# An audio tower on one core: another order for Silus, relu, bias addition and decay rows, decay transfers by halves, and a dt product of four moving columns

## The edit

On TensorE the transpose of the decay rows moves from before the first z projection to after the transposes of x. On ScalarE the second x Silu and the first z Silu move forward, around the Silus of B and C; relu moves ahead of them, and staging and the copy of the decays come after them. On GpSimd the bias addition moves ahead of the decays, the product of dt with A moves to VectorE, and two scatters (units v) are split around the second gate. The decays' first rows are stored as soon as they are copied, with a semaphore for each half, and each half is loaded once its own stores are done. The dt product moves only the four dt columns of the weights in place of 128.

```diff
                 def decays_out(b):
-                    sp.wait_ge(S.cum_ready, b + 1)
+                    sp.wait_ge(S.dect_copied, b + 1)
                     for n in range(2):
                         later(sp, db_here[n], 32 * (b - 1))
                     for n in range(2):
                         sp.dma_start(dec_rows_of[b % 2, n, 0:8, :], dec_st[b % 2][8 * n:8 * n + 8, 0, :])\
-                            .then_inc(S.dec_stored, 16)
+                            .then_inc(dec_stored[n], 16)
+                    sp.wait_ge(S.cum_ready, b + 1)
+                    for n in range(2):
                         sp.dma_start(dec_rows_of[b % 2, n, 8:12, :], dec_st[b % 2][8 * n + 4:8 * n + 8, 1, :])\
-                            .then_inc(S.dec_stored, 16)
+                            .then_inc(dec_stored[n], 16)
 
                 def decays_in(b):
-                    sp.wait_ge(S.dec_stored, 64 * (b + 1))
                     for n in range(2):
+                        sp.wait_ge(dec_stored[n], 32 * (b + 1))
                         later(sp, S.m_ready, 2 * (b - 1) + n + 1)
...
@@ def windows(n), TensorE
                         pe.wait_ge(S.tanh_done, n)
+                        later(pe, S.dect_copied, n - 1)
...
@@ def dt_projection(b, t), TensorE
-                        last = product(psum[0:CH, 1, 128 * j:128 * j + 128],
+                        last = product(psum[0:CH, 1, NH * j:NH * j + NH],
                                        [v[:, j // 2, t0:t0 + CH] for v in hnT2[b % 2]],
-                                       [v[:, 516:644] for v in w_in2], True, True)
+                                       [v[:, 640:644] for v in w_in2], True, True)
...
@@ TensorE's step
-                    if b is not None: dec_rows(b, a); projection(b, 2, None); x_rows(b)
+                    if b is not None: projection(b, 2, None); x_rows(b); dec_rows(b, a)
...
@@ ScalarE: dec_copy(b), and its step
-                    later(act, S.dec_stored, 64 * (b - 1))
+                    later(act, dec_stored[0], 32 * (b - 1))
+                    later(act, dec_stored[1], 32 * (b - 1))
...
-                    if d is not None: hhT_copy(d); stage(d)
-                    if b is not None: bc_silu(b)
+                    if d is not None: hhT_copy(d)
                     if a is not None: relu(a)
+                    if b is not None: silu(b, 1); bc_silu(b); silu(b, 2)
+                    if d is not None: stage(d)
                     if b is not None: dec_copy(b)
-                    if b is not None: silu(b, 1)
                     if c is not None: square(c, 0)
-                    if b is not None: silu(b, 2)
                     if d is not None: shared_silu(d)
...
@@ GpSimd: decay_of(b), and its step
-                    link(pool, S.pool_link, nc.gpsimd.tensor_tensor(
-                        dA, dt[b % 2], a_neg[:, :, :].rearrange("p j h -> p (j h)"), ALU.mult))
...
                     if v is not None and v < UNITS - 5: scatter(v, (2,))
+                    if a is not None: add_bias(a)
                     if b is not None: decay_of(b)
-                    if a is not None: add_bias(a)
                     if c is not None: gate(c, 0)
-                    if v is not None and v < UNITS - 5: scatter(v, (3,))
                     if a is not None: rstd_of(a)
+                    if v is not None and v < UNITS - 5: scatter(v, (3,), (0,))
                     if c is not None: gate(c, 1)
+                    if v is not None and v < UNITS - 5: scatter(v, (3,), (1,))
...
@@ VectorE: dt_first(b) reads the four columns; the end of dt_rest(b)
-                    V.scalar_tensor_tensor(dt[b % 2], uu, 0.0, tt, ALU.max, ALU.add)\
+                    own(V.scalar_tensor_tensor(dt[b % 2], uu, 0.0, tt, ALU.max, ALU.add))
+                    if b == 0:
+                        dve.wait_ge(S.a_ready, 1)
+                    V.tensor_tensor(dA, dt[b % 2], a_neg[:, :, :].rearrange("p j h -> p (j h)"), ALU.mult)\
                         .then_inc(S.dt_ready, 1)
```

More of the change, by code:

```diff
@@ L454, in audio_tower @@
                  "stats_ready rstd_ready hn_ready hnT_psum hnT_ready pd_ready dtu_ready ip_ready ip_used "
-                 "bc_psum bc_begun bc_used bct_ready nab_ready exp_ready dt_ready dec_ready px_ready xd_ready g_ready dect_psum dect_copied cum_ready dec_stored db_here0 db_here1 scan_done "
+                 "bc_psum bc_begun bc_used bct_ready nab_ready exp_ready dt_ready dec_ready px_ready xd_ready g_ready dect_psum dect_copied cum_ready dec_stored0 dec_stored1 db_here0 db_here1 scan_done "
                  "m_ready y_psum t_ready yg_ready sq_ready sq_summed po_ready pr_ready ms_ready rr_ready "
-                 "po_used dve_link pool_link "
+                 "po_used dve_link pool_link a_ready "
                  "spare_filled st_zeroed ve8_ready rs8_ready xst_ready hhT_psum hhT_ready lg_psum "
@@ L465, in audio_tower @@
         db_here = (S.db_here0, S.db_here1)
+        dec_stored = (S.dec_stored0, S.dec_stored1)
         scattered = [sem(f"scattered{q}") for q in range(NXS)]
@@ L1315, in _ @@
                                                    ALU.mult, ALU.add)
-                link(pool, S.pool_link, last)
+                last.then_inc(S.a_ready, 1)
                 pool.wait_ge(ld_bias, 16)
@@ L1371, in rs8_of, with scatter @@
                         .then_inc(S.rs8_ready, 1)
-                def scatter(u, js):
+                def scatter(u, js, ks=(0, 1)):
                     g = group_of(u)
@@ L1380, in scatter @@
                     for j in js:
-                        for k in range(2):
+                        for k in ks:
                             col = 8 * (u - GROUPS[g][0]) + 2 * j + k
@@ L1477, in dt_first @@
                     ins = V.tensor_tensor(uu.rearrange("p (j h) -> p j h", h=NH),
-                                          psum[0:CH, 1, :].rearrange("p (j n) -> p j n", n=128)
-                                          [:, :, 124:128],
+                                          psum[0:CH, 1, 0:4 * NH].rearrange("p (j h) -> p j h", h=NH),
                                           dtb[:, :].unsqueeze(1).broadcast_to([CH, 4, NH]), ALU.add)
```

## The program it belongs to

```
h = tokens(x)                 # 9-tap convolution of 32 x 256 x 64, scaled by window norms, tanh, + bias, relu
h = h + mamba2(layernorm(h))  # 32 sequences of 248 tokens, width 128
h = h + experts(layernorm(h)) # 16 experts, 2 chosen, shared part, then a feed-forward layer

# inside mamba2:
zxbcdt = x @ in_proj_w                       # 256 z, 256 x, 128 B and C, 4 dt: 644 columns
xBC    = silu(causal_conv(xBC, 4 taps) + conv_b)
dt     = softplus(dt + dt_bias)              # 4 heads
decay  = exp(dt * -exp(A_log))
h_t    = decay_t * h_(t-1) + (dt_t * x_t) B_t ;  y_t = h_t C_t     # by chunks of 124 tokens
y      = (y + D_skip * x) * silu(z), normalized by its root mean square, @ out_proj_w
```

## Baseline

| | |
|---|---|
| median of 3 runs | 1006.86 us (1005.67 to 1007.0) |
| profiled execution, its own time | 1006.43 us |
| its span | 1004.6 us |
| mean granted TensorE clock | 0.925 of full speed |
| busy: TensorE | 884.3 us (88%) |
| busy: VectorE | 705.7 us (70%) |
| busy: GpSimd | 632.8 us (63%) |
| busy: ScalarE | 505.6 us (50%) |
| chain that ended last | PE 51%, POOL 19%, DVE 13%, issue 10%, ACT 3%, DMA 2% |

### Its profile

How to read it: one execution, slowest core, us unless ns; L and a number is a source line. 1 busy time by engine, 2 the same in 40 slices (tenths; PEclk the granted TensorE clock), 3 DMA queues, 4 the chain that set the end, 5 groups by cost and what they waited for, 6 DMA issues and landing times.

```text
span 1004.6 us, 22015 instructions
## 1 busy us (share of the span) xinstructions
PE 884.3 (88%) x6084; PEld 763.7 (76%) x6085; DVE 705.7 (70%) x2051; ACT 505.6 (50%) x1291; POOL 632.8 (63%) x633
## 2 busy tenths in 40 slices
PE   3889999889888998899876479999999999579998
PEld 2667778668766877677664379999999999568887
DVE  4478888787777867787678455665665555599993
ACT  3444556545454445444532335555555555465663
POOL 5446557787778777886776776545555545366561
PEclk8779999999998989998896679999999999779999
DMA  8322222202321222112219512332222222224332
GB/s 179 96 70 72 70 71 81 76 27 86 86 76 51 62 86 76 49 54 76 76 58 296 175 51 81 84 85 67 68 64 56 62 68 61 60 81 120 95 100 52
DMA packets 77686, 82.90 MB, mean 83 GB/s; under 512 B 20832, under 2 KB 63131, under 8 KB 77616
## 3 DMA queue, kind: packets, MB, share of 16 engines
q1 hardware_dynamic: 69072, 65.69, 24.5%
q0 software_dynamic: 8544, 16.34, 5.0%
HBM read 59.24 MB, written 24.00 MB: 83 GB/s over the span
## 4 chain that ended last, share of the span: by engine, by line
PE 51%; POOL 19%; DVE 13%; issue 10%; ACT 3%; DMA 2%; SPq 1%; DVEq 0%; POOLq 0%; ACTq 0%
PE psum L986 13%; PE psum L971 13%; POOL x_slots L1383 5%; DVE arena L1881 4%; PE psum L873 4%; POOL arena L1331 3%; POOL arena L1359 3%; PE psum L891 3%; PE psum L668 3%; POOL rs L1366 2%; PE psum L669 2%; PE psum L670 2%; PE psum L777 2%; PE psum L816 2%; DVE arena L1886 2%
## 5 line engine op out<-in xcount | busy, mean ns | idle before, releaser
L1215 ACT ACTIVATE arena<-psum,arena 128x128 f32<-128x128 f32 x556 | 158.5, 368 | 128.9 <-PE psum L971 128.9
L1417 POOL DMA_INDIRECT y_tokens<-arena x139 | 139.5, 1004 | 129.3 <-DVE arena L1831 98.3
L971 PE MATMUL psum<-arena 128*128 128x128 f32 x1112 | 150.0, 279 | 6.0 <-DVE arena L1824 3.3
L986 PE MATMUL psum<-arena 128*128 x1112 | 154.2, 282 | 0.4 <-DVE arena L1831 0.4
L1383 POOL DMA_INDIRECT x_slots<-arena,idx x128 | 131.7, 1029 | 33.0 <-issue 32.7
L971 PEld LDWEIGHTS psum<-arena 128*128 128x128 f32 x1112 | 137.9, 195 | 7.0 <-issue 4.0
L986 PEld LDWEIGHTS psum<-arena 128*128 128x128 f32 x1112 | 136.5, 193 | 5.7 <-issue 0.8
L1818 DVE COPY arena<-arena 128x644 f32 x139 | 78.0, 561 | 73.0 <-issue 57.8
L1824 DVE TENSOR_SCALAR arena<-psum,lng,lnb 128x128 f32<-128x128 f32 x139 | 56.9, 409 | 41.4 <-PE psum L980 40.7
L1526 DVE TENSOR_TENSOR_SCAN arena<-arena 124x992 f32<-124x992 f32 x32 | 70.9, 2216 | 4.1 <-DMA arena<-dec_rows_of 4.0
L1353 POOL TENSOR_TENSOR arena<-arena 128x496 f32<-128x496 f32 x32 | 39.5, 1235 | 50.5 <-DVE arena L1555 50.5
(11 more groups left out here) (283 smaller groups left out, 2209.1 us busy)
## 6 DMA issues: line engine op xcount, KB each, us to landing
arena<-dec_rows_of SPq DMA_DIRECT2D x32, 651.0 KB
arena<-x_slots SPq DMA_DIRECT2D x139, 64.5 KB
arena<-y_tokens SPq DMA_DIRECT2D x16, 448.0 KB
arena<-in_x SPq DMA_DIRECT2D x16, 256.0 KB, 2.9
out_tokens<-arena SPq DMA_DIRECT2D x16, 224.0 KB
arena<-dec_rows_of SPq DMA_DIRECT2D x32, 69.8 KB
y_tokens<-arena POOLq DMA_INDIRECT x139
x_slots<-zero_src SPq DMA_DIRECT2D x33, 64.5 KB, 3.3
```

Source lines behind the costliest of these rows:

```text
L971: last = nc.tensor.matmul(psum[:, 2 + b.q % 2, k * 128:(k + 1) * 128], w1_blk[b.q % 4][:, k * 128:(k + 1) * 128], hT[b.q % 2], start=True, ...
L986: last = nc.tensor.matmul(psum[:, 4 + c.q % 2, 0:F], EHT[c.q % 2][:, k * 128:(k + 1) * 128], w2[:, ds(at + k * F, F)], start=(k == 0), sto ...
L1215: last = nc.scalar.activation(EHT[t.q % 2][:, k * 128:(k + 1) * 128], psum[:, 2 + t.q % 2, k * 128:(k + 1) * 128], ACT.Silu, bias=w1_blk[t ...
L1417: nc.gpsimd.indirect_dma_start(out=y_tokens, out_offset=bass.IndirectOffsetOnAxis(ap=xb[t.q][:, F:F + 1].bitcast(i32), axis=0), in_=YO[t.q ...
```

## Expected

For the first half of the span TensorE sets the pace, not alone: busy 30.06 us of a step of about 33.5 us. The sum was given as 1007 - 34 - 1.5 + 5 = 978 us, range 967 to 992.

## Measured

New time over old: 0.9606, so faster.

The changed kernel took 967.02 us (median of 4 runs, 962.74 to 970.18) where the kernel before took 1006.49 us in the same runs: a ratio of 0.9606, 95% interval 0.9565 to 0.9647, or 39.5 us less. The forecast was 978 us, 29 us less; the measured time lies on the lower edge of its range. The profiled execution took 970.18 us, its span is 968.4 us.

A forecast was written before the change was run, and what follows sets the result against it.

The forecast's parts named there:

- The waits go: TensorE's waits at the transposes of x (26.2 us) and of the decays (7.7 us) go, up to 33.9 us.
- Relu was to begin 4.1 us earlier: On ScalarE, with the bias addition ahead of both decay operations, relu can begin about 4.1 us earlier, the Silu close behind.
- Something comes back at the transposes of h: TensorE's wait for ScalarE there, 18.7 us, may grow 0.3 to 0.6 us in each of 12 steps: 4 to 7 us.
- A little clock may be gained: TensorE's granted clock may rise a little, since the steps ran at 0.95; no time was put on it.
- The narrower dt product takes 1 to 2 us off: On TensorE, twelve matmuls already start 0.11 us apart, seemingly bound by weight loads; 1 to 2 us gained in all.
- The rival: Decay loads land after VectorE wants to scan, 2 us or more in each of 16 steps: about 1012 us; slower 0.04.
- 1.34 us a step off GpSimd: Of GpSimd's 26.45 us busy time a step, 1.34 us, the product, moves to VectorE.

## Afterwards

### Why the prediction had the mechanism right and the size and two terms wrong

The main cause of the 39.5 us: in each step from the seventh on, TensorE waited at the transposes of x for the second x Silu, because that Silu was held on ScalarE from two sides, by relu, which waits for the bias addition on GpSimd, and by the copy of the decays, which waits for their power and transpose. Putting the bias addition ahead of the decays and the new orders of TensorE and ScalarE in together, with nothing else of the change, took away both holds and brought 1006.57 us to 968.09 us. One alone gave 1009.49 us (bias addition first) and 997.13 us (orders of TensorE and ScalarE).

What failed in the forecast is its prices: the 34 us for the waits left out the slower work at half clock that came with them, the 5 us that were to come back did not, and the narrower dt product, counted as 1.5 us of gain, cost 11.

**The waits go: right.** The forecast was that the waits at the transposes of x and at that of the decays, 26.2 and 7.7 us, would go. They fell to 0.5 and 2.0 us (0.6 and 4.7 us with the dt product back at 128 columns, where TensorE is not at half clock ahead of them). The forecast explained it by the bias addition and, for the decays, by their transposes coming later, and left the price of one part alone open; the runs show that the bias order without the other two orders moves the wait, to 33.7 us at the transpose of the decays. Relu was to begin 4.1 us earlier. Counted from the end of the scatter ahead, it began 5.66 us behind it before and 2.67 us after, 3.0 us earlier, since the bias addition, now right behind the scatter, took 2.37 us there where it had taken 1.27 us.

**Something comes back at the transposes of h: wrong.** This term, 4 to 7 us more at the wait for ScalarE that stood at 18.7 us, was an estimate whose 0.3 to 0.6 us a step had no row behind it. In the kernel after, the wait is 13.8 us, and 17.0 us with the dt product back at 128 columns, where no late step has a fall of the clock. In the two of the last ten steps without a fall of the clock it is 0.30 and 0.94 us, what it was before (0.3 and 0.93 us); in the others it is gone, since TensorE, at half clock just ahead, comes there later. The chain that it waits for, over VectorE, GpSimd and ScalarE, starts at TensorE's own row sums, so both ends of that stretch shift together when a wait elsewhere in the step goes.

**A little clock may be gained: the right sign, but not in the sum, far too small, and hidden by another part.** This is the term that was missing. Before, a fall to half clock came in each late step, in the wait of 2.1 us or at most 1.4 us behind it. In this timeline of the kernel before and this one of the kernel after, the same four matmuls of the shared layer follow the transposes of x:

```profile
189.35 1.65 PE L777 MATMUL psum<-ident,arena 128*124 128x128 f32 x8 [2.10 <-ACT arena L1105]
190.80 2.99 PE L873 MATMUL psum<-arena,w_s 128*128 128x496 f32 x4
```

```profile
279.20 1.03 PE L781 MATMUL psum<-ident,arena 128*124 128x128 f32 x8
...
280.18 1.83 PE L877 MATMUL psum<-arena,w_s 128*128 128x496 f32 x4
```

Behind the wait they took 2.99 us, without it 1.83. So each late step lost, beside its 3.4 to 3.5 us of idle time, 1.6 to 3.0 us to slower work (busy 28.77 and 29.65 us in steps at 0.95 and 30.16 at 0.90, against 27.20 and 27.75 us at 1.00). With the whole change and a dt product of 128 columns the ten late steps took 284.12 us in place of 331.92: 25.7 us of idle time and 22.1 us of busy time. The Trainium skill says on its page TensorE: Matmul & The Clock Gate, section What's actually happening, that the gate goes by how busy the engine has been recently; the falls at these waits agree with it. The falls of the changed kernel do not follow from the busy time that the trace shows (30.15 us of 30.15 in a step at a mean clock of 0.89), and there the measurement decides. In the kernels whose waits in these steps were at most 1.24 us each, though up to 2.2 us in sum, and whose dt product had 128 columns, the clock stayed at 1.00; in the two that have one part of the orders each, with a wait of 1.75 to 2.75 us in every late step, it fell in every one.

**The narrower dt product takes 1 to 2 us off: wrong, it costs 11 us.** Its twelve matmuls start 0.108 us apart at 4 columns and 0.111 us at 128, so that it saves 0.03 us a step. (The Trainium skill, on the page TensorE: Matmul & The Clock Gate, section Back-to-back issue gap, puts the spacing of weight load and matmul pairs at about 81 ns for 128 columns; the trace has 111 ns, and the measurement decides.) And it takes the clock down. In the kernel after, the row sums of one column and the dt product stand behind each other, with no idle time, and the rows behind them slow down:

```profile
259.01 0.93 PE L841 MATMUL psum<-ones_col,arena 128*124 128x1 f32 x8
259.80 0.25 PE L671 MATMUL psum<-w_in_hi,hnT_hi 128*124 128x4 f32 x1
259.91 0.25 PE L672 MATMUL psum<-w_in_lo,hnT_hi 128*124 128x4 f32 x1
...
261.95 0.83 PE L794 MATMUL psum<-arena 64*124 64x248 f32 x2
...
263.89 0.76 PE L671 MATMUL psum<-hnT_hi,w_tap_hi 128*128 128x496 f32 x1
264.45 0.61 PE L672 MATMUL psum<-hnT_lo,w_tap_hi 128*128 128x496 f32 x1
```

At full clock the last three take 0.68, 0.47 and 0.39 us. With 128 columns put back in the changed kernel there was no fall in any of these steps, and the kernel took 956.06 us (954.72 to 956.61) in place of 967.02 (962.74 to 970.18). With 4 columns put into the kernel that has the orders alone, the falls came in six of the ten late steps and the time went from 968.09 to 975.06 us. So the narrow product calls the falls. The changed kernel's runs spread over 7.4 us, at mean granted clocks of 0.924 to 0.945, and the fastest is the one at 0.945; those with 128 columns spread over 1.9 us. That the number of falls makes the difference is likely, but only one run of each kernel has a timeline.

**The scatters around the second gate: not counted, and worth about 12 us.** Once the first two waits are gone, the next wait is that of the transposes of hn for the layer norm of a, whose reciprocal root stood on GpSimd behind two scatters (transfers that GpSimd issues). With the scatters put back together ahead of the root the kernel with 128 columns went from 956.06 to 968.53 us, and the wait rose to 15.3 us.

In sum: -38.5 us for the new orders on GpSimd, TensorE and ScalarE, -12.0 for the rest with the dt product at 128 columns (968.09 to 956.06 us), which is what the split scatters are worth by themselves, and +11.0 for the narrow dt product: -39.5 us. The forecast had -34 for the waits, -1.5 for the dt product and +5 for what comes back, which adds up to 976.5 us and not to the 978 us that it names. It priced the waits without the clock that they took (22.1 us of busy time in the late steps, once the dt product leaves the clock alone), put +5 where nothing came back, missed the next wait on the path, and had the sign of the dt product wrong; the first three outweighed the fourth. That the time still came out at the lower edge of the range is luck in part: the 11 us that the narrow product cost hid as much of gain that was not counted. The rival, that the decay loads land too late for VectorE's scans, did not occur: VectorE's waits for these loads, 4.0 us before, are no longer among its waits after. Its price does not add up either: 16 steps of 2 us on top of 978 us are 1010 us, not 1012. The forecast also took 1.34 us a step off GpSimd for the product of dt with A; behind the bias addition this product takes 0.22 us there, and moving it to VectorE, together with the transfers by halves, changed the time from 968.09 to 968.53 us, which is nothing.

### What to carry to other kernels

When an instruction is held through two chains, price the pair: taking one hold away may only show the other, or make the kernel slower. Price a wait of TensorE by the step's length against one at full granted clock, not by its idle time alone, and list the wait that comes next on the path before the first one is taken away. Before making a matmul narrower, see whether its rows start any closer together; where they do not, the narrower form saves nothing and may cost clock.

### What was not expected of the hardware

The granted clock fell to half while TensorE had no idle time in the trace: in eight of ten steps of the changed kernel, some 5 to 6 us behind the start of the transposes of hn. Just ahead, output products, row sums of 1 column and the dt product of 4 columns stood in a row. With 128 columns in the same 1.3 us of work it did not fall. What of the run ahead of the fall, beside the width of this product, decides it was not tried. Two of the kernels with 128 columns were idle for about 2 us in each of these steps and kept their clock; the changed kernel, in eight steps idle for 0 to 0.1 us, did not.

On GpSimd two operations took 0.9 to 1.1 us longer when they stood right behind a scatter. In the late steps of the kernel before, the product of dt with A stood there and took 1.34 us, and the bias addition, farther from it, 1.27 us. With the bias addition put first, and nothing else changed, it is the other way round:

```profile
228.30 2.17 POOL L1324 TENSOR_TENSOR arena<-arena,tokb 124x512 f32<-124x512 f32 x1 [0.28 <-ACT arena L1062]
230.42 0.23 POOL L1344 TENSOR_TENSOR arena<-arena,a_neg 124x16 f32<-124x16 f32 x1
```

So most of the 1.34 us belonged to the place and not to the product.
